# The third pass's single-row fetches on SyncE and ScalarE: six per group behind VectorE's one-hot, in place of 128 per tile in one go

### What does this kernel compute?

```python
x = _layernorm(x + _L0_gnn_ref(...))          # first pass over the edges
x = _layernorm(x + _L1_gnn_ref(...))          # second pass
x = _layernorm(x + _L2_gnn_ref(x, ...))       # third pass
x = _layernorm(x + _L3_gnn_ref(x, ...))       # fourth pass

def _L2_gnn_ref(x, edge_index, W, b):
    ...
    h = x @ W
    msgs = h[src] * norm[:, None]
    out = jax.ops.segment_sum(msgs, dst, num_segments=n) + b
    return jax.nn.gelu(out, approximate=False)
```

### What does the change do?

`PACE` is 6. `due(q, g)` says which rows lane q (0 is SyncE, 1 is ScalarE) issues at group g: those of tile k in 22 steps of six, from 24 groups ahead of the group that uses it to three groups ahead. `fetch` now goes through the groups, and ahead of each step it waits for VectorE's one-hot of that group. Steps whose group would lie before group 0 have no such wait; SyncE's first tile has nine of them. The wait for a free buffer stays. Rows are issued with one load of addresses for six, before with one for 16. The fourth pass takes its steps from the same `due`, with the numbers that it had.

```diff
+PACE = 6
@@
+        def due(q, g):
+
+            k, step = divmod(g - (lanes[q][0] // 4 - 4 * APART), 4 * APART)
+            return [(k, step * PACE, min(PACE, P - step * PACE))] if 0 <= k < len(lanes[q]) and step * PACE < P else []
+
         def fetch(e, engine, q):
 
-            for k, t in enumerate(lanes[q]):
-                if k >= DEEP:
-                    e.wait_ge(s_mm, lanes[q][k - DEEP] // 4 + 1)
-                for p in range(0, P, 16):
-                    rows_of(e, engine, q, k, p, 16)
+            for g in range(lanes[q][0] // 4 - 4 * APART, GR):
+                for k, p, n in due(q, g):
+                    if g >= 0:
+                        e.wait_ge(s_S, g + 1)
+                    if p == 0 and k >= DEEP:
+                        e.wait_ge(s_mm, lanes[q][k - DEEP] // 4 + 1)
+                    rows_of(e, engine, q, k, p, n)
@@
                     e.activation(v, v, ACT.Gelu).then_inc(s_gelu, 1)
-                    k, step = divmod(g - (lanes[1][0] // 4 - 4 * APART), 4 * APART)
-                    if 0 <= k < len(lanes[1]) and step * 6 < P:
-                        rows_of(e, mybir.EngineType.Activation, 1, k, 6 * step, min(6, P - 6 * step))
+                    for k, p, n in due(1, g):
+                        rows_of(e, mybir.EngineType.Activation, 1, k, p, n)
```

### What does the profiler show before the change?

The page is one execution under the profiler, slowest core; times in us unless marked ns, Lnnn a source line. Parts: engine busy times, 40 slices in busy tenths (PEclk is TensorE's granted clock), DMA queues, the critical chain, the costliest instruction groups (busy, mean ns, idle before and its releaser), DMA issues. The chain is left out here.

```text
span 10233.8 us, 126404 instructions
## 1 busy us (share of the span) xinstructions
PE 5292.6 (52%) x27385; PEld 4412.5 (43%) x27385; DVE 5166.2 (50%) x11738; ACT 2355.7 (23%) x7991; POOL 6125.5 (60%) x6653
## 2 busy tenths in 40 slices
PE   1544544447356555565573333333345666666665
PEld 1433443336245444444452232222235555555553
DVE  4644554446466666666652222222235555555566
ACT  1212221224244444444450000000012111111114
POOL 5666666662556555555515666666656666666664
PEclk8666666657677777778785666556667666666667
DMA  4222222223444444444421111111114333333331
GB/s 110 46 47 47 47 47 47 47 45 95 94 98 101 99 99 99 99 100 99 94 66 43 46 45 46 45 44 46 46 48 114 102 103 102 102 102 102 102 103 45
DMA packets 876674, 770.31 MB, mean 75 GB/s; under 512 B 388487, under 2 KB 735372, under 8 KB 875553
## 3 DMA queue, kind: packets, MB, share of 16 engines
q0 software_dynamic: 229424, 526.62, 20.2%
q1 hardware_dynamic: 630335, 229.55, 9.5%
q10 hardware_dynamic: 16184, 6.05, 0.3%
HBM read 707.25 MB, written 54.31 MB: 74 GB/s over the span
## 5 line engine op out<-in xcount | busy, mean ns | idle before, releaser
L1024 POOL DMA_INDIRECT rows_h<-t_d,idx x1563 | 1479.3, 946 | 1027.8 <-PE pn_h L1165 445.3
L590 POOL DMA_INDIRECT rows_sum<-t_d,idx x1532 | 1445.3, 943 | 1055.3 <-issue 430.7
L590 POOL DMA_INDIRECT rows_mlp<-t_d,idx x1548 | 1468.6, 949 | 809.0 <-issue 411.8
L1024 POOL DMA_INDIRECT rows<-t_d,idx x1477 | 1396.0, 945 | 797.3 <-issue 410.5
L1165 PE MATMUL pn_h<-S_h,rows_h 128*128 128x128 f32 x6252 | 1095.8, 336 | 329.7 <-ACT rows_h L1064 191.3
L1165 PEld LDWEIGHTS pn_h<-S_h,rows_h 128*128 128x128 f32 x6252 | 1024.8, 245 | 493.5 <-issue 464.8
L787 DVE TENSOR_TENSOR big<-big,pn_sum 128x512 f32 x391 | 269.4, 689 | 1753.3 <-remote 1406.5
L1064 ACT ACTIVATE rows_h<-rows_h,wc_h 128x64 f32<-128x64 f32 x4688 | 1139.8, 333 | 31.6 <-issue 20.5
L635 PE MATMUL pre_mlp<-dw_mlp,ST_mlp 128*128 128x128 f32 x3126 | 679.0, 382 | 371.8 <-issue 128.7
L642 PE MATMUL pn_sum<-zb_sum 128*128 128x512 bf16 x391 | 223.3, 571 | 1219.2 <-DVE big L787 611.2
L635 PEld LDWEIGHTS pre_mlp<-dw_mlp,ST_mlp 128*128 128x128 f32 x3126 | 597.1, 284 | 426.9 <-issue 400.6
(11 more groups left out here) (363 smaller groups left out, 8817.8 us busy)
## 6 DMA issues: line engine op xcount, KB each, us to landing
dw_mlp<-bd_d SPq DMA_DIRECT2D x1563, 64.0 KB
frow_sum<-t_d SPq DMA_DIRECT2D x2048, 0.5 KB
frow_sum<-t_d ACTq DMA_DIRECT2D x1920, 0.5 KB
frow_mlp<-t_d ACTq DMA_DIRECT2D x1920, 0.5 KB
frow_h<-t_d SPq DMA_DIRECT2D x1792, 0.5 KB
lrb_h<-lrrow_d SPq DMA_DIRECT2D x196, 128.0 KB
lrb_mlp<-lrrow_d SPq DMA_DIRECT2D x98, 256.0 KB
rows_h<-t_d,idx POOLq DMA_INDIRECT x1563
```

What stands on the lines that cost most here:

```text
L590: e.indirect_dma_start(rows[:, g % NR, j, :], None, table, bass.IndirectOffsetOnAxis(ap=idx[:, b, t:t + 1].bitcast(I32), axis=0)).then_inc ...
L1024: e.indirect_dma_start(rows[:, g % NR, j, :], None, table, bass.IndirectOffsetOnAxis(ap=idx[:, b16, t:t + 1].bitcast(I32), axis=0)).then_i ...
```

### What were the times without the change?

| | before |
|---|---|
| median of 3 runs | 10338.81 us |
| lowest and highest | 10324.62 and 10373.15 us |
| the profiled execution's own time | 10235.53 us |
| its span | 10233.8 us |
| mean granted TensorE clock | 0.68 |
| busy: TensorE matmul / VectorE / ScalarE / GpSimd | 52% / 50% / 23% / 60% |
| third pass: first and last gather issued | 5318.7 and 7605.7 us |

### What did the forecast say?

The prediction took GpSimd's gathers and SyncE's late rows to bound the third pass; winning about 30 us of the 103.4 us reaching GpSimd gave 10338.8 - 30 = 10309 us, range 10215 to 10400 us.

### Faster or slower?

Run time went up by 1.1%.

| | before | after |
|---|---|---|
| median | 10340.36 us (6 runs) | 10453.34 us (6 runs) |
| lowest and highest | 10319.39 and 10373.15 us | 10426.75 and 10479.08 us |
| ratio | | 1.0112, 95% interval 1.0095 to 1.0128 |
| span of the profiled execution | 10233.8 us | 10469.5 us |
| third pass, first to last gather | 2287.0 us | 2434.2 us (5378.6 to 7812.8) |

The change makes the kernel slower by 1.1%, about 113 us. The two profiled executions differ by more, 235.7 us, of which 147 us lie in the third pass; of the rest 60 us are there before the pass begins, in code that is the same in both. The profiled execution of the kernel before took 10235.5 us, less than any of its six runs in the table, so the two traces aren't a matched pair.

The account below looks back on a forecast made before the run.

Parts of the forecast that it names:

- What bounds the pass: Third pass: GpSimd gathers nearly all the time; SyncE's late rows make TensorE wait 280.1 us, of which 103.4 us reach GpSimd.
- SyncE stays behind its gates: SyncE, third pass: six rows need about 6.5 us, more than a group lasts, so it goes on as now.
- The cost of an address load: Address loads for six rows: about 0.4 us each, 22 per tile in place of 8, mostly hidden behind slow row issue.
- The slower case: SyncE's late lane: 14 more loads per tile, 5.6 us per tile, 90 us over 16 tiles, so 10430 us.
- The price of 0.4 us: Time to load addresses for six rows, read from the gap between the Gelu's end and the first issue.
- The gain of about 30 us from moving rows behind the one-hot: Third pass: part of the rows leaves the slow stretches, winning a quarter to a third of the 103.4 us.
- the forecast's own step on the gates: SyncE, third pass: six rows take about 6.5 us, longer than a group, so SyncE stays behind its gates.
- The 1.97 us for six rows: Issue time of six rows when a group has been consumed, where gates open; basis for the gain of about 30 us.
- The mean gains nothing from ScalarE's slower pace: Third pass: ScalarE's rows now also lie in the last stretch, so its 6% more gathers bring the mean nothing.
- the fast stretch near the end: Last 200 us of the third pass, ScalarE silent: 142 gathers against 134, 6%.

### Why was the prediction wrong?

The kernel was forecast to be slightly faster, 10309 us with a range up to 10400 us, and became slower by 1.1%, at 10453 us. The main cause is the number of address loads on SyncE: 352 in place of 128 for the same 2048 rows. With SyncE alone loading six addresses at a time, and no waits for VectorE's one-hot, the kernel took 1.0135 times as long as the kernel before (1.0113 to 1.0157); with all of the change's waits for the one-hot and sixteen addresses per load it took 0.9997 times as long (0.9987 to 1.0008). Below, SyncE's lane is the run of its 2048 single-row fetches in the third pass, and a gate is the wait for the one-hot ahead of six of them.

- **What bounds the pass: right.** The forecast had SyncE's lane as the late one, issuing without a pause, with one wait of TensorE per tile that SyncE fetches, and part of it passed on to GpSimd. It stayed so: 16 waits after, 388.7 us where there were 280.1 us. GpSimd, which waits for TensorE to free its buffers, lost 233.5 us to them in place of 103.4 us. The clean measure is the kernel that differs from the one before by SyncE's loads of six alone: its lane lasts 130 us longer (2354.8 us, before 2225.0 us), and it takes 128 us more than the kernel before on the same chip. In all seven traces the pass lasts 60 to 67 us longer than SyncE's lane, so the lane sets it.
- **SyncE stays behind its gates: right for nearly all of them.** The forecast had a group of rows take longer than a group of the pass, so that the gates are open when SyncE gets there. SyncE waited at 55 gates, 39.4 us of 2374 us. With sixteen addresses per load it waited at 5, for 5.0 us.
- **The cost of an address load, which the forecast took as mostly hidden: wrong, and this is the step that failed.** The slower case was named with its mechanism, 14 more loads per tile at 0.4 us, 90 us in all and 10430 us, and then most of it was set aside as hidden behind the slow issue of the rows. A load isn't hidden there: on SyncE the step from one row's issue to the next is 1.92 us with a load between and 1.00 us without. The price of 0.4 us was too low as well. It is the gap between the end of ScalarE's Gelu and its first row in the fourth pass, and the next group in the same view of the trace before has 0.98 us (the two lines under this list). The trace before also held the price on the lane that matters: there SyncE's step is 2.03 us with a load and 1.02 us without. What 224 more loads cost in the end is less than that, because the other steps got shorter: when nothing but SyncE's loads was changed, the lane grew from 2225.0 to 2354.8 us, 0.6 us for each.
- **The gain of about 30 us from moving rows behind the one-hot: wrong.** With the gates and sixteen addresses per load the kernel took 0.9997 times as long as before. GpSimd's share of the waits was 91.1 us, 12 us less than before, but it was as low, 90.3 us, with SyncE's lane left without gates and only ScalarE's changed, so SyncE's gates don't explain it. A lane that runs late finds nearly every gate open, so the gates hardly change when it issues. That follows from the forecast's own step on the gates, and leaves no room for the gain that it added. The 1.97 us for six rows, from which the gain was argued, was one favourable case too: the next six rows took 3.71 us (second line under this list).
- **The mean gains nothing from ScalarE's slower pace: right.** The forecast had the fast stretch near the end, where ScalarE was done, lose its advantage. With ScalarE's lane alone paced, from 7200 to 7400 us there were 137 gathers where there had been 139, and from 7000 to 7200 us 136 where there had been 133, and the kernel took 0.9999 times as long as before (0.9987 to 1.0011).

ScalarE in the fourth pass of the kernel before, the group after the one that the forecast read (start us, us, instruction, idle before):

```profile
8007.06 0.63 ACT L606 ACTIVATE rows_mlp<-rows_mlp 128x512 f32<-128x512 f32 x1 [3.05 <-issue]
8008.67 3.71 ACTq L517 DMA_DIRECT2D frow_mlp<-t_d  x6
```

The Trainium skill bears on this twice. Its page "DMA: Bandwidth & Descriptors", section "Latency and other measured facts", gives a tensor_load a floor of about 600 ns and says that the compiler unrolls to amortize it. The trace agrees in size for the usual case: SyncE's loads take 0.80 to 0.83 us on average for six addresses and 0.75 to 0.90 us for sixteen, so that between these two sizes the load is paid per instruction and fewer addresses in one save nothing. It doesn't agree on a floor: after the change 78 of SyncE's 352 loads took less than 600 ns, the shortest 3 ns. And "Trainium Kernel Development and Optimization", section "Key Constraints", says that issuing DMAs from several engines saves only the sequencer's issue time. Here that time is what decides: the DMA engines are busy for a share of 0.17 in the windows, while SyncE issues rows to the end of the pass and waits at gates for only 39.4 us of it.

### What carries over to other kernels?

When DMAs are issued one row at a time from an engine's queue, count all that the engine's queue does per row, the address loads too, and compare it with the time in which the row is needed; where such a lane sets the pass, every load that smaller batches add lengthens the pass, here by 0.6 us each. Change the number of rows behind a gate and the number of addresses per load separately: six rows behind a gate with sixteen addresses per load cost nothing here, six addresses per load cost 1%. Gates gained nothing on a lane that hardly ever waits at them, and gates and 22 loads per tile cost nothing on one with slack.

### What did the runs show of the hardware?

Two things weren't expected. First, a load of addresses on SyncE costs about the same for six (mean 0.80 to 0.83 us) as for sixteen (0.75 to 0.90 us), but 1.45 us for 32.

Second, SyncE and ScalarE both issue their rows slowly where GpSimd's gathers come densely. Two stretches of 12.5 us of the kernel before, tile view of the fetched rows (count, min/median/max ns), the first with 9 gathers issued, the second with 5:

```profile
L517 SPq DMA_DIRECT2D frow_sum<-t_d x6: 13/698/709, 6406.6 to 6417.9; - x6
L517 ACTq DMA_DIRECT2D frow_sum<-t_d x6: 3/697/700, 6406.6 to 6418.6; - x6
L517 SPq MOVE frow_sum<-t_d x6: 5/688/701, 6407.3 to 6419.3; - x6
```

```profile
L517 ACTq DMA_DIRECT2D frow_sum<-t_d x30: 12/214/688, 6443.0 to 6455.3; - x30
L517 SPq MOVE frow_sum<-t_d x27: 3/29/707, 6442.3 to 6455.3; - x27
L517 SPq DMA_DIRECT2D frow_sum<-t_d x27: 3/228/780, 6443.0 to 6455.3; - x27
```

Six of SyncE's rows go out in the one and 27 in the other, and even the `MOVE` ahead of each row's issue takes about 0.69 us in place of 0.03 us. The DMA engines are far from full in both (a share of 0.21 and 0.09). The two stretches are no exception: of the 136 stretches of 12.5 us from 5450 to 7150 us, the 123 with seven or more gathers have 10.3 of SyncE's rows on average, and the 13 with six or fewer have 23.5. So the average of 1.09 us per row is one of slow and fast stretches, and SyncE catches up while GpSimd stands still. This is a coincidence in time and not yet a cause: no kernel here changed the gathers alone, and what SyncE and ScalarE wait for in the slow steps stays open.
